# Reordering the sub-chunk scan of a fused DCT and Mamba-style kernel on TensorE, VectorE and ScalarE

**Trace summary.** One profiled execution on the slowest core, in us unless ns is written; L12 is line 12 of the kernel. 1 busy time (PEld: TensorE's weight loads), 2 busy tenths in 40 slices (PEclk: granted clock), 3 DMA queues, 4 the chain that ended last, 5 costly groups with the idle time before them and its releaser, 6 DMA issues. The chain is left out here.

```text
span 394.2 us, 11448 instructions
## 1 busy us (share of the span) xinstructions
PE 342.0 (87%) x5008; PEld 193.9 (49%) x5008; DVE 254.7 (65%) x506; ACT 198.9 (50%) x329; POOL 93.9 (24%) x99
## 2 busy tenths in 40 slices
PE   3469987999799998999999988999799988987773
PEld 1134654565544754465644754465544754545430
DVE  3744676658557786668457786668647785637534
ACT  1033554475536655474536655474636654483531
POOL 2400244003420234003420234003520234002500
PEclk9759996999879998999779998999879996999855
DMA  8852215110260225111260225111330225020202
GB/s 280 187 133 72 58 37 117 46 34 5 58 161 14 78 57 121 43 35 57 58 162 13 79 57 117 46 33 59 77 90 13 78 55 111 2 59 33 58 0 106
DMA packets 21265, 28.58 MB, mean 72 GB/s; under 512 B 15328, under 2 KB 15328, under 8 KB 21216
## 3 DMA queue, kind: packets, MB, share of 16 engines
q1 hardware_dynamic: 21216, 27.86, 26.9%
HBM read 8.19 MB, written 4.19 MB: 31 GB/s over the span
## 5 line engine op out<-in xcount | busy, mean ns | idle before, releaser
L1079 PE MATMUL ba<-gmat,xdt 64*32 64x64 f32 x2048 | 46.9, 237 | 13.7 <-DVE gmat L587 11.0
L1079 PEld LDWEIGHTS ba<-gmat,xdt 64*32 64x32 f32 x2048 | 34.5, 116 | 40.5 <-issue 24.8
L334 POOL TENSOR_TENSOR gs<-gs,mhalf 128x1 f32<-128x1 f32 x16 | 8.8, 548 | 133.6 <-DVE gs L407 133.6
L348 POOL TENSOR_TENSOR xdt<-xbt,g_dt 128x256 f32<-128x256 f32 x32 | 22.1, 716 | 74.9 <-DVE xd L556 74.9
L958 PE MATMUL fa<-uu,conv_w 128*128 128x512 f32 x64 | 34.1, 614 | 0.0
L959 PE MATMUL fa<-uu,conv_w 128*128 128x512 f32 x64 | 32.6, 591 | 0.0
L587 DVE TENSOR_TENSOR gmat<-bb,cbs 128x512 f32<-128x512 f32 x32 | 21.3, 686 | 17.1 <-ACT bb L795 16.9
L769 ACT ACTIVATE xbc<-fa,wgt 128x512 f32<-128x512 f32 x32 | 21.7, 679 | 13.2 <-PE fa L959 13.2
L362 POOL TENSOR_TENSOR gmat<-gmat,cbs 128x512 f32<-128x512 f32 x16 | 20.3, 1267 | 32.1 <-ACT gmat L795 32.1
L339 POOL TENSOR_TENSOR x<-x_in,x 128x1024 f32<-128x1024 f32 x7 | 16.5, 2360 | 39.3 <-DVE x L468 39.3
L764 ACT ACTIVATE zs<-fa 128x512 f32<-128x512 f32 x16 | 9.6, 597 | 29.0 <-PE fa L948 29.0
(11 more groups left out here) (144 smaller groups left out, 751.9 us busy)
## 6 DMA issues: line engine op xcount, KB each, us to landing
uu<-u SPq DMA_DIRECT2D x32, 256.0 KB, 4.0
x_in<-in_x SPq DMA_DIRECT2D x8, 512.0 KB, 5.4
ystack<-mlp SPq DMA_DIRECT2D x16, 256.0 KB, 3.9
out<-res SPq DMA_DIRECT2D x8, 512.0 KB, 3.1
rrow<-in_rrows SPq DMA_DIRECT2D x4, 512.0 KB, 8.9
ct<-xbc SPq DMA_DIRECT2D x16, 128.0 KB, 2.3
wgt<-in_weight SPq DMA_DIRECT2D x1, 803.5 KB, 6.3
cst<-in_const SPq DMA_DIRECT2D x1, 520.0 KB, 4.5
```

Source lines behind the costliest of these rows:

```text
L348: nc.gpsimd.tensor_tensor(xdt[:, b, :, :, at:at + HDIM], turned_x(b)[:, :, odd::2, :], per_head(g_dt[:, :], b)[:, :, odd::2, :], ALU.mult)\
L1079: last = mm(ba[r:r + 2 * HDIM, s, j * SUB:(j + 1) * SUB], xdt[steps, b, i, pair, odd * 2 * HDIM:(odd + 1) * 2 * HDIM], gmat[i][steps, b, 2 ...
```

**Starting point.**

- median of 3 runs: 397.27 us (397.01 to 402.16)
- profiled execution: 396.02 us, span 394.2 us
- TensorE matmuls busy: 342.0 us, 87%
- VectorE busy: 254.7 us, 65%
- ScalarE busy: 198.9 us, 50%
- GpSimd busy: 93.9 us, 24%
- mean granted TensorE clock: 0.894

**Reference program.**

```python
x = x + dct2d(_gn(x))                      # rows and columns times a 32x32 cosine matrix
x = x + mixer(_gn(x))

def mixer(x):
    u = x.reshape(Bb, C, L).transpose(0, 2, 1)
    zxbcdt = u @ in_proj_w.T               # split in z0, x0, z, xBC, dt
    dt = softplus(dt + dt_bias)
    xconv = silu(causal convolution of xBC with 4 taps + conv_b)   # split in xs, Bm, Cm
    A = -exp(A_log)
    def step(hstate, inp):
        xt, dtt, Bt, Ct = inp
        dA = exp(dtt * A)
        hstate = hstate * dA[:, :, None, None] + dtt[:, :, None, None] * xt[..., None] * Bt[:, None, None, :]
        return hstate, einsum('bhpn,bn->bhp', hstate, Ct)
    y = scan(step)(...) + D * xs
    y = y * silu(z)
    y = y * rsqrt(mean(y * y) + EPS) * norm_w
    out = concatenate([silu(z0) * x0, y]) @ out_proj_w.T
    s = out.mean(over pixels)
    s = sigmoid(relu(s @ se_w1.T + se_b1) @ se_w2.T + se_b2)
    return out * s
```

**Change tried.** On TensorE the differences of units 0 and 1 go ahead of the second pass of the DCT; the state term `state_y` is split in its two halves, of which the second comes after `main` of units 0 and 1; the second half of the output product comes after the first half of the state term; and the second normalization's sums come before the output gates. Units 2 and 3 exchange their difference banks. The two small products of the output gates go from bank `fsm` to the first bank of `fa`. On VectorE the DCT result is taken out ahead of the second half of `y_norm`, and the rest is put in the new order. On ScalarE `u` follows six of the eight exponentials and not five, the direct term comes ahead of the copy of `cbs`, and the output sums are split. The waits follow the moves.

```diff
--- before.py
+++ after.py
@@ -162,10 +162,10 @@
         bsm = ps("bsm", [P, HALF])
         ba = ps("ba", [P, 2, HALF])
         bb = ps("bb", [P, 2, HALF])
-        diff_banks = bb[:, 0, :], bb[:, 1, :], bsm[:, :], fa[:, 1, :]
+        diff_banks = bb[:, 0, :], bb[:, 1, :], fa[:, 1, :], bsm[:, :]
         entering = bsm[:, 0:STATE * LINKS].rearrange("p (a k) -> p a k", k=LINKS)
         dt_ps = fsm[:, 128:128 + CHUNKS * SIDE]
-        se1_ps, se2_ps = fsm[0:32, 16:17], fsm[:, 17:18]
+        se1_ps, se2_ps = fa[0:32, 0, 0:1], fa[:, 0, 1:2]
         sums_ps = bsm[:, 0:GCOLS]
         total_ps = fsm[:, 32:32 + SUBS]
         csum_t = bsm[0:GCOLS, 2 * GCOLS:2 * GCOLS + P]
@@ -648,19 +648,19 @@
                 if later(n):
                     y_norm(n - 1, 0)
                 state(n)
+                dct_out(m)
                 if later(n):
                     y_norm(n - 1, 1)
-                dct_out(m)
                 main(n, range(0, 2))
+                state_y(n, 0)
                 if later(n):
                     out_mean(n - 1)
-                state_y(n, 0)
+                norm2_stats(m)
                 main(n, range(2, 3))
+                state_y(n, 1)
+                norm_var(m, 1)
                 if later(n):
                     out_relu(n - 1)
-                norm2_stats(m)
-                state_y(n, 1)
-                norm_var(m, 1)
                 main(n, range(4, 5))
                 norm_shift(m, 1)
                 main(n, range(5, 8))
@@ -813,11 +813,10 @@
                 act.wait_ge(yln_ready, 2 * n + s + 1)
                 nc.scalar.activation(ba[:, s, :], ba[:, s, :], ACT.Exp, scale=-0.5).then_inc(yr_ready, 1)
 
-            def out_sum(n):
-                for s in range(2):
-                    act.wait_ge(o_done, 2 * n + s + 1)
-                    nc.scalar.activation(out_of(n)[:, s * HALF:(s + 1) * HALF], out_bank(n, s), ACT.Identity,
-                                         accum_out=osum[:, s:s + 1]).then_inc(o_ready, 1)
+            def out_sum(n, s):
+                act.wait_ge(o_done, 2 * n + s + 1)
+                nc.scalar.activation(out_of(n)[:, s * HALF:(s + 1) * HALF], out_bank(n, s), ACT.Identity,
+                                     accum_out=osum[:, s:s + 1]).then_inc(o_ready, 1)
 
             def out_exp(n):
                 act.wait_ge(se2_done, n + 1)
@@ -835,19 +834,21 @@
                 if later(n):
                     y_rms(n - 1, 0)
                     y_rms(n - 1, 1)
+                direct(n, 1)
                 cb(n)
+                main(n, range(0, 2))
                 decay_exp(n, 0)
-                main(n, range(0, 2))
                 if later(n):
-                    out_sum(n - 1)
+                    out_sum(n - 1, 0)
                 decay_exp(n, 1)
-                main(n, range(2, 4))
+                main(n, range(2, 3))
+                if later(n):
+                    out_sum(n - 1, 1)
+                main(n, range(3, 6))
+                norm2(m)
                 if later(n):
                     out_exp(n - 1)
-                direct(n, 1)
-                main(n, range(4, 5))
-                norm2(m)
-                main(n, range(5, 8))
+                main(n, range(6, 8))
                 gates_exp(m)
                 gates_ln(m)
                 nc.scalar.preload_act_table_set(silu)
@@ -873,20 +874,22 @@
             sums(PAIRS - 1)
             y_rms(PAIRS - 2, 0)
             y_rms(PAIRS - 2, 1)
+            direct(PAIRS - 1, 1)
             cb(PAIRS - 1)
-            direct(PAIRS - 1, 1)
+            main(PAIRS - 1, range(0, 2))
             decay_exp(PAIRS - 1, 0)
-            main(PAIRS - 1, range(0, 2))
             decay_exp(PAIRS - 1, 1)
-            main(PAIRS - 1, range(2, 5))
-            out_sum(PAIRS - 2)
-            main(PAIRS - 1, range(5, 8))
+            out_sum(PAIRS - 2, 0)
+            main(PAIRS - 1, range(2, 6))
+            out_sum(PAIRS - 2, 1)
+            main(PAIRS - 1, range(6, 8))
             y_square(PAIRS - 1, 0)
             y_rms(PAIRS - 1, 0)
             y_square(PAIRS - 1, 1)
             y_rms(PAIRS - 1, 1)
             out_exp(PAIRS - 2)
-            out_sum(PAIRS - 1)
+            out_sum(PAIRS - 1, 0)
+            out_sum(PAIRS - 1, 1)
             out_exp(PAIRS - 1)
 
         @block.tensor
@@ -903,8 +906,6 @@
                 norm(m, 0)
 
             def norm2(m):
-                if later(m):
-                    pe.wait_ge(se_exp, m - 1)
                 norm(m, 1)
 
             def dct1(m):
@@ -931,15 +932,15 @@
             def project_z0(m, s):
                 if s == 0:
                     pe.wait_ge(dct_ready, m + 1)
+                    if later(m):
+                        pe.wait_ge(se_exp, m - 1)
                 elif later(m):
                     pe.wait_ge(g_ready, products(m - 1, 4))
                 mm((fa, bb)[s][:, 0, :], W["z0"], u[:, s * HALF:(s + 1) * HALF], start=True, stop=True).then_inc(z0_done, 1)
 
             def project_x0(m, s):
-                if s == 0:
-                    pe.wait_ge(l_ready, CHUNKS * m)
-                elif later(m):
-                    pe.wait_ge(g_ready, products(m - 1, 5))
+                if later(m):
+                    pe.wait_ge(g_ready, products(m - 1, 6 - s))
                 mm((fa, bb)[s][:, 1, :], W["x0"], u[:, s * HALF:(s + 1) * HALF], start=True, stop=True).then_inc(x0_done, 1)
 
             def project_z(m):
@@ -963,7 +964,7 @@
 
 
                 pe.wait_ge(gate_ready, m + 1)
-                pe.wait_ge(e_ready, 2 * m)
+                pe.wait_ge(l_ready, CHUNKS * m)
                 mm(bsm[:, 0:GCOLS], C["suf"], g_a[:, :], start=True, stop=True)
                 mm(csum_t, g_a[:, :], C["tri"], start=True, stop=True).then_inc(gsum_done, 1)
 
@@ -1011,29 +1012,28 @@
                                   xbt[b][r, k, at:at + STATE], start=True, stop=True)
                 last.then_inc(s_done, 1)
 
-            def state_y(n):
-
-                pe.wait_ge(st_ready, n + 1)
+            def state_y(n, s):
+
+                if s == 0:
+                    pe.wait_ge(st_ready, n + 1)
                 if n == PAIRS - 1:
                     pe.wait_ge(yn_ready, 4 * n)
-                for s in range(2):
-                    if later(n) and n < PAIRS - 1:
-                        pe.wait_ge(o_ready, 2 * n - 1 + s)
-                    for j in range(1 - s, CHUNKS):
-                        q = s * CHUNKS + j
-                        for b in range(2):
-                            for half in range(2):
-                                at = (1 - b) * CH + half * STATE
-                                r = slice(at, at + STATE)
-                                y_at = b * CH + half * STATE
-                                last = mm(ba[y_at:y_at + STATE, s, j * SUB:(j + 1) * SUB], st_t[r, q - 1, :],
-                                          (ct if at == BROW[b] else xbc)[b][r, q * SUB:(q + 1) * SUB], start=True, stop=True)
-                    last.then_inc(yi_done, 1)
+                elif later(n):
+                    pe.wait_ge(o_ready, 2 * n - 1 + s)
+                for j in range(1 - s, CHUNKS):
+                    q = s * CHUNKS + j
+                    for b in range(2):
+                        for half in range(2):
+                            at = (1 - b) * CH + half * STATE
+                            r = slice(at, at + STATE)
+                            y_at = b * CH + half * STATE
+                            last = mm(ba[y_at:y_at + STATE, s, j * SUB:(j + 1) * SUB], st_t[r, q - 1, :],
+                                      (ct if at == BROW[b] else xbc)[b][r, q * SUB:(q + 1) * SUB], start=True, stop=True)
+                last.then_inc(yi_done, 1)
 
             def decay_to(n, s):
 
                 if s == 0:
-                    pe.wait_ge(drows_loaded, DROWS_SENT * n + DROWS_SENT)
                     pe.wait_ge(st_ready, n + 1)
                 else:
                     pe.wait_ge(e_ready, 2 * n + 1)
@@ -1049,12 +1049,13 @@
 
                 if v == 0:
                     pe.wait_ge(cbs0_ready, n + 1)
+                    pe.wait_ge(drows_loaded, DROWS_SENT * n + DROWS_SENT)
                 if v == 1:
                     pe.wait_ge(cbs_ready, n + 1)
-                if v == 2:
+                if v == 2 and n + 1 < PAIRS:
+                    pe.wait_ge(dct_ready, n + 2)
+                if v == 3:
                     pe.wait_ge(e_ready, 2 * n + 2)
-                if v == 3 and n + 1 < PAIRS:
-                    pe.wait_ge(dct_ready, n + 2)
                 if v >= 4:
                     if on_pool(v - 4):
                         pe.wait_ge(l_ready, CHUNKS * n + v - 3)
@@ -1147,25 +1148,26 @@
                 state(n, 0)
                 cb(n, 1)
                 state(n, 1)
+                diff(n, 0)
+                diff(n, 1)
                 dct2(m)
                 decay_to(n, 0)
-                diff(n, 0)
-                diff(n, 1)
                 if later(n):
```

(24 more changed lines are left out.)

**Forecast.** TensorE was taken to bound the kernel: 16 us of removable idle time less 3 us of new waits gives 13 us, plus 3 to 4 us of clock, together 16 to 17 us, so 381 us, range 371 to 392.

**Outcome.** New time over old: 0.9243, so faster.

| | before | after |
|---|---|---|
| median | 397.14 us (396.85 to 402.16, 4 runs) | 371.18 us (366.94 to 375.25, 4 runs) |
| ratio of the time, 95% interval | | 0.9243 (0.9108 to 0.9378) |
| profiled execution, span | 396.02 us, 394.2 us | 369.41 us, 367.6 us |
| mean granted TensorE clock | 0.894 | 0.936 |
| TensorE matmuls busy | 342.0 us, 87% | 329.5 us, 90% |

The ratio compares undisturbed executions alone, which is why it says a little more than the quotient of the two medians, 0.935. The change made the kernel about 7.6% faster.

The account below looks back on a forecast made before the run.

Parts of the forecast that it names:

- What bounds the kernel: Whole kernel: TensorE, busy 40.78 us in a stretch of 44 us, so its idle time and clock count.
- The idle time: TensorE's waits, largest late in the scan (11.0 us): about 16 us removable, less 3 us, so 13 us gained.
- new waits: State term waiting for the first output sum, second output product for the second normalization: 3 us taken back.
- `u` would be in time: ScalarE, u behind six exponentials: ends near 239.1, TensorE arrives near 240.3, so no new hole.
- The clock: TensorE's low clock: some 0.5 us a pair comes back over seven pairs, 3 to 4 us; part may only move.
- The reason given for the clock: TensorE late in the scan: clock 0.57 across 242 to 246, right behind the hole that ends at 241.45.
- The way to the other side: Decay-row transfers 2 us late: eight pairs lose 16 us; with 0.5 us a pair for u, 401 us; slower 0.05.

**Why the prediction had the direction right and the size wrong.**

The forecast was 381 us with a range of 371 to 392. The kernel went from 397.14 to 371.18 us; by the ratio of 0.9243 it would be about 367 us. Some 26 to 30 us were gained where 16 were forecast.

**What bounds the kernel: right.** TensorE stayed the bound. It is busy 97.5% of the six middle pairs after (237.19 of 243.15 us) and was 93.3% before (248.12 of 266.03 us), and the time went down by its idle time and by its clock.

**The idle time: right.** The forecast was 16 us removable less 3 us of new waits, 13 us. Measured over the whole span it fell from 52.2 to 38.1 us, 14.1 us less, of which 11.9 us lie in the six middle pairs (17.9 us before, 6.0 after). TensorE's wait for VectorE's products, above all that of unit 5, went from 11.0 to 0.6 us over the whole span and the wait for the transposed state from 5.0 us to nothing. The new wait for the first output sum is 2.5 us. That `u` would be in time held too, with half the margin: it was said to end 1.2 us before TensorE arrives; in a pair of the changed kernel `u` ends at 225.93 and TensorE starts on it at 226.50, 0.6 us later and without a wait.

**The clock: the term that was mis-sized.** The forecast took back 0.5 us a pair, 3 to 4 us, on the ground that part of the low clock would only move. Measured: TensorE's busy time in the six middle pairs fell from 248.1 to 237.2 us with the same instructions, 10.9 us or 1.8 us a pair. The granted clock over them rose from 0.93 to 0.98, and four of six pairs have no low stretch at all. That is almost half of the gain, and the 7 us by which it exceeds the forecast are most of the miss. Over the whole span busy time fell by 12.5 us.

**The reason given for the clock: not borne out.** The forecast read the low clock as coming right behind the hole, TensorE's wait late in the scan for the product of unit 5. In the pair that it looked at that is so: the hole ends at 241.5 and the clock falls at 242.5. But with extra matmuls filling the hole in the old order the clock fell all the same in five of the six middle pairs, 2.9 to 7.1 us before the extra matmuls began, and the kernel was no faster (395.88 to 405.41 us against 395.69 to 399.45). With the order of `u` alone changed the hole was gone, the clock in the profiled execution stayed at 0.92, and the time was 386.98 us. In the trace of before itself three of the six falls begin ahead of their pair's hole, one of them at 106.0 with the hole at 107.3.

**What carries the gain.** About half is idle time of TensorE that the new order removes (14.1 of the 26.6 us between the profiled spans), most of it the wait for the product of unit 5; the rest is busy time (12.5 us), by a clock that rose from 0.93 to 0.98 in the middle pairs. Giving `u` its new place on ScalarE alone gave 10.5 us. Everything but that gave 11.9 us (385.56 us). The whole gave 26.0 us. Added, the two parts would give 375.1 us, and the four executions of the changed kernel took 366.94 to 375.25, so by the times the parts are worth from nothing to 8 us more together than added. The profiled executions show where such an excess lies: TensorE's busy time in the middle pairs was 248.1 us before, 250.4 with the order of `u` alone, 247.2 with all but it, and 237.2 with both. In these executions each part removes idle time, and only both together keep the clock up in most pairs. The differences of units 0 and 1 ahead of the second DCT pass matter less: with them put back the kernel took 372.55 us, at the most some 5 us more, which the noise doesn't confirm. What in the scan the clock answers to stays open. The stretch of small matmuls is shorter in the changed kernel (11.0 us in a pair before, 7.1 us after), but that was not isolated, and the kernel with all but the order of `u`, which runs the same program on TensorE, had a fall in every pair.

**How busy TensorE was, and the clock.** The Trainium skill, "TensorE: Matmul & The Clock Gate", Part 1, says that the gate follows how busy TensorE has recently been, with two rates, 1.2 and 2.4 GHz. The traces agree on the two rates: 1.00 and 0.50 in stretches that hold no change. On how busy the engine was they give no simple rule. With 9.7 us idle in 257 us all six pairs had a fall, and with 6.0 us in 243 us two had; but with the two differences put back there were 10.9 us idle in 247 us and two falls, and in the changed kernel the clock fell at 143.1 after five microseconds in which TensorE was busy without a break.

**The way to the other side did not happen.** The forecast's way to a slower kernel was that the six transfers of decay rows would land too late for a difference moved ahead. No wait of TensorE for them shows in the changed kernel; in one pair the differences start at 213.23, straight after the state products.

**What to carry to other kernels.**

Where TensorE is over 90% busy and its granted clock dips once an iteration, price the dip in full, by the busy time of the same instructions in an iteration with and without it, and don't assume that it only moves. Look at the clock in steps of 1 us before naming what caused a dip: the wait that stands beside it may begin after it. Test the parts of a reordering together as well as alone: here two parts worth 2.7% and 3.1% alone were worth 7.6% together, though in times that spread by 2% part of the excess may be noise.

**What the hardware showed that was not expected.**

- The same order of instructions runs with and without a low stretch: the six middle pairs of the changed kernel take from 39.45 us, with a clock of 1.00, to 42.95 us, with 0.92. Its executions spread from 366.94 to 375.25 us.
- The clock can fall while TensorE is busy without a break. In the kernel with the filled hole it went from 1.00 at 238 to 0.50 at 240 with TensorE busy for all of each microsecond, on small matmuls.
- Small holes may go with several times their length, or with nothing more. One edit on ScalarE brought back waits of 3.9 us over six pairs, and busy time grew by 10.0 us, by the clock. Putting the two differences back brought 4.9 us of idle time, and busy time did not grow (236.0 against 237.2 us). Why the two differ is open.
